# Mixture of experts after a scan and an attention layer: the issue order of the down projections of expert pairs 0 to 2

### What is the reference?

```python
logits = flat @ router_w.T                     # flat: 512 x 64
probs = softmax(logits)
topk_probs, topk_idx = top_k(probs, 2)         # normalised, spread to gates (512 x 8)
h1 = einsum('nc,ehc->neh', flat, w1)           # "up": H = 682
h3 = einsum('nc,ehc->neh', flat, w3)           # "up"
h = silu(h1) * h3                              # "glu"
y = einsum('neh,ech->nec', h, w2)              # "down"
out = einsum('ne,nec->nc', gates, y)
```

### Which lines change?

The first three down groups of pairs 0, 1 and 2 are no longer issued behind step 7 of their own pair. All six are issued behind step 1 of the next pair. Pair 3 keeps its two runs of three. TensorE does the same products, and nothing changes on the other engines.

```diff
@@ -1176,13 +1176,14 @@
                     if pair == 0 and s == 1:
                         router()
                     if pair and s == 1:
-                        for j in range(GROUPS // 2, GROUPS):
+                        for j in range(GROUPS):
                             downs(pair - 1, j)
                     if s == 7:
                         if pair:
                             turn_pair(pair - 1)
-                        for j in range(GROUPS // 2):
-                            downs(pair, j)
+                        if pair == PAIRS - 1:
+                            for j in range(GROUPS // 2):
+                                downs(pair, j)
             for j in range(GROUPS // 2, GROUPS):
                 downs(PAIRS - 1, j)
```

### What does the profiler show before the change?

How to read it: one execution, slowest core, us unless ns; L and a number is a source line. 1 busy time by engine, 2 the same in 40 slices (tenths; PEclk the granted TensorE clock), 3 DMA queues, 4 the chain that set the end, 5 groups by cost and what they waited for, 6 DMA issues and landing times.

```text
span 211.9 us, 2562 instructions
## 1 busy us (share of the span) xinstructions
PE 197.5 (93%) x749; PEld 85.8 (40%) x749; DVE 163.8 (77%) x268; ACT 137.0 (65%) x249; POOL 97.1 (46%) x117
## 2 busy tenths in 40 slices
PE   5798999999999989799999879989999999999992
PEld 1433444463335434353434326846333333333331
DVE  5381899999999999999999976575575953843843
ACT  3345899998979889989888803545863352442531
POOL 7842676779889877998888840000000000000000
PEclk9999999999999999999999999999999999999999
DMA  5519898440354474365555200000000000000000
GB/s 149 121 40 231 147 215 169 167 133 0 84 154 162 137 253 141 129 208 171 201 186 182 96 0 0 0 0 3 0 0 0 2 3 0 0 0 0 3 2 25
DMA packets 16421, 18.61 MB, mean 88 GB/s; under 512 B 8037, under 2 KB 9510, under 8 KB 16406
## 3 DMA queue, kind: packets, MB, share of 16 engines
q1 hardware_dynamic: 16230, 18.34, 31.4%
q10 hardware_dynamic: 176, 0.10, 0.2%
HBM read 18.21 MB, written 0.23 MB: 87 GB/s over the span
## 4 chain that ended last, share of the span: by engine, by line
PE 62%; POOL 23%; issue 7%; DVE 3%; DMA 2%; POOLq 1%; SPq 1%; ACT 0%; DVEq 0%
POOL rings L395 22%; PE ps L1144 19%; PE ps L924 11%; PE ps L1159 10%; DMA w_xp<-xproj_dram 2%; PE ps L1043 2%; PE ps L949 2%; PE ps L891 2%; PE ps L966 2%; PE ps L852 1%; PE ps L878 1%; PE ps L873 1%; PE ps L910 1%; PE ps L1166 1%; PE ps L1039 1%
## 5 line engine op out<-in xcount | busy, mean ns | idle before, releaser
L666 DVE TENSOR_TENSOR_SCAN rings<-rings,ps 128x512 f32<-128x512 f32 x64 | 75.0, 1203 | 0.4
L924 PE MATMUL ps<-rings,ident 128*128 128x512 f32 x128 | 68.1, 614 | 5.5 <-POOL rings L395 4.9
L395 POOL TENSOR_TENSOR rings<-rings,cr 128x512 f32<-128x512 f32 x47 | 58.8, 1270 | 10.3 <-DVE rings L666 10.2
L823 DVE TENSOR_TENSOR rings<-ps,si 128x512 f32<-128x512 f32 (+1 forms) x44 | 30.4, 691 | 25.3 <-ACT si L570 24.4
L570 ACT ACTIVATE si<-ps 128x512 f32<-128x512 f32 (+1 forms) x44 | 26.3, 597 | 32.8 <-PE ps L1144 32.5
L485 ACT ACTIVATE rings<-delta,a_neg 128x510 f32<-128x510 f32 x64 | 43.8, 711 | 5.6 <-DVE rings L666 5.5
L1144 PE MATMUL ps<-fd,wup 64*128 64x512 f32 (+1 forms) x176 | 41.5, 607 | 0.6 <-DVE fd L758 0.5
L656 DVE TENSOR_TENSOR ps<-ps,du 128x512 f32<-128x512 f32 x48 | 31.9, 677 | 0.9 <-PE ps L1043 0.6
L924 PEld LDWEIGHTS ps<-rings,ident 128*128 128x128 f32 x128 | 21.2, 189 | 27.1 <-POOL rings L395 23.0
L1144 PEld LDWEIGHTS ps<-fd,wup 64*128 64x128 f32 (+1 forms) x176 | 15.9, 182 | 24.5 <-issue 14.1
L395 POOL TENSOR_TENSOR rings<-rings 128x512 f32<-128x512 f32 x16 | 20.2, 1273 | 7.3 <-DVE rings L666 6.0
(11 more groups left out here) (196 smaller groups left out, 178.0 us busy)
## 6 DMA issues: line engine op xcount, KB each, us to landing
cr<-c_rows SPq DMA_DIRECT2D x48, 256.0 KB, 3.3
wup<-w_up_dram SPq DMA_DIRECT2D x8, 341.0 KB, 4.9
wdn<-w_down_dram SPq DMA_DIRECT2D x4, 160.0 KB
wdn<-w_down_dram SPq DMA_DIRECT2D x4, 128.0 KB
w_conv<-conv_w_dram SPq DMA_DIRECT2D x1, 384.0 KB, 4.5
xc<-x_chan_dram SPq DMA_DIRECT2D x2, 128.0 KB, 3.9
w_conv<-conv_w_dram SPq DMA_DIRECT2D x1, 192.0 KB, 3.8
xg<-x_grp_dram SPq DMA_DIRECT2D x1, 128.0 KB, 2.9
```

The costliest lines, as they stand in the source:

```text
L395: nc.gpsimd.tensor_tensor(hc[:, q], hs[:, q], cr[:, row_slot(n)] if k else cs[:, q], ALU.mult).then_inc(weighted, 1)
L666: nc.vector.tensor_tensor_scan(hs[:, q, :], da[:, q].rearrange("p b l -> p (b l)"), driven(q), 0.0, ALU.mult, ALU.add).then_inc(scanned, 1)
L823: nc.vector.tensor_tensor(gated[0:rows, S % GATED, :], ps[0:rows, BANK_H + 2 * (S % 3) + 1, :], si[0:rows, S % 2, :], ALU.mult).then_inc(g ...
L924: nc.tensor.matmul(ps[:, BANK_Y, :], ident[:], hc[:, q % BODY, :], start=False, stop=last_state).then_inc(y_ready if last_state else summe ...
```

### What were the times without the change?

| | before |
|---|---|
| device time, median of 2 runs | 214.5 us |
| device time of the profiled execution | 213.63 us |
| span of its trace | 211.9 us |
| TensorE matmuls, busy | 197.5 us (93%) x749 |
| VectorE, busy | 163.8 us (77%) x268 |
| ScalarE, busy | 137.0 us (65%) x249 |
| L1144, up products, busy | 41.5 us x176 instructions |
| L1159, down products, busy | 22.4 us x96 instructions |
| L570, silu on ScalarE, mean of one | 597 ns |
| L823, glu on VectorE, mean of one | 691 ns |
| granted clock of TensorE, 139 to 212 us | 1.00 |

### What was predicted before the run?

TensorE was taken to bound the experts, so the change could only add or remove waits. Terms 2.4 + 0.6 + 0.3 - 0.3 made +3.0 us, so 217.5 us, in a range of 216.0 to 219.3.

### What happened to the run time?

Change in run time: +1.2%.

| | before | changed |
|---|---|---|
| device time, median | 213.67 us (10 runs, 213.15 to 214.96) | 216.65 us (11 runs, 214.25 to 219.02) |
| ratio | 1 | 1.0119, 95% interval 1.0081 to 1.0157 |
| device time of the profiled execution | 213.63 us | 217.28 us |
| span of its trace | 211.9 us | 215.5 us |
| TensorE matmuls, busy | 197.5 us | 197.7 us |

The ratio makes 2.5 us more, between 1.7 and 3.4, so the kernel is slower, by less than 2%. It is taken from the fast executions alone, which leaves out the two longest of the eleven (218.18 and 219.02 us, over 1.5% above the fastest); the medians, of all, are 2.98 us apart. The work of TensorE is the same; the expert stage (the last row, which is used from here on) is 2.94 us longer.

The account below looks back on a forecast made before the run.

Parts of the forecast that it names:

- TensorE bounds the experts, and only waits can change: Expert stage: up and down runs follow without a gap, matmuls keep number and size, so only waits come or go.
- Pair 0, +2.4 net of what was paid already: Pair 0 without downs behind step 7: ScalarE's table loads and exponential stall TensorE, then softmax operations; net +2.4 us.
- a stall of 2.2 us at step 11: Pair 0: TensorE finishes step 10 by about 153.0 us, then waits for step 8's glu until about 155.2: 2.2 us.
- 0.4 more at step 12: Pair 0: three softmax operations behind step 8's glu hold up the next glu and so step 12, about 0.4 us.
- less 0.2: Pair 0: about 0.2 us is paid already, as five steps took 4.93 us where 0.90 each makes 4.5.
- The chain through silu and glu: Pair 0: ScalarE's second load ends at 153.84 us; 0.60 silu and 0.69 glu follow, to about 155.2.
- Pairs 1 and 2, 0.6 and 0.3 from the two operations of `add_pair`: Behind step 7: `add_pair`, done in 1.41 us, loses its cushion; stalls of 0.6 us in pair 1, 0.3 in pair 2.
- Three switches between down and up fewer save 0.1 each, 0.3 in all: TensorE in the expert stage: three fewer down/up switches save perhaps 0.1 us each, 0.3 off the sum.
- The strongest way to no slowdown: Down run of 5.6 us lets VectorE catch up, waits vanish, table-load stall is much shorter; ends near 214.4 us.
- the waits of 0.2 and 0.4 us in the ups of pairs 0 and 1: Waits TensorE already pays in pairs 0 and 1, which vanish in the no-slowdown case; 0.2 and 0.4 us.
- The prediction's mechanism: Three down groups behind step 7, 2.80 us needing no new glu, are a cushion hiding ScalarE's loads and `add_pair`.
- 3.5 us on the waits: Stalls counted: 2.2 and 0.4 us in pair 0, 0.6 in pair 1, 0.3 in pair 2.

### Why the prediction came out as it did

The prediction said 217.5 us, 3.0 more than 214.5, in a range of 216.0 to 219.3; the medians are 216.65 us against 213.67. The ratio of 1.0119 (1.0081 to 1.0157) makes 2.5 us more, the medians are 2.98 us apart, and in the traces the expert stage grew by 2.94 us, from 64.98 to 67.92. The prediction started from the median of two runs before, 0.8 us above the later one of ten.

The main cause is ScalarE's two function table loads behind step 7 of pair 0. In the kernel before, the three down groups issued there kept TensorE at work for 2.8 us from 150.28 us on, while ScalarE loaded, took the exponential and loaded again, from 151.01 to 153.84 us. Without them TensorE makes the ups of steps 8 to 10 and stands for 2.39 us, until VectorE's product (glu) of step 8 is done. The experiments close this from both sides. With pair 0 alone put back into two runs the stage was 65.68 us, so that pair 0 holds 2.24 of the 2.94 us. Taking the table loads out of the changed kernel (a copy stood in for the exponential, so that its gates are not the softmax's) shortened pair 0 by 2.59 us (20.53 to 17.94), and taking them out of the kernel before changed nothing (18.29 both times).

Point by point:

- *TensorE bounds the experts, and only waits can change.* So it was: its busy time was 197.5 us before and 197.7 after, and the added time is in gaps ended by VectorE's glu.
- *Pair 0, +2.4 net of what was paid already: a stall of 2.2 us at step 11, 0.4 more at step 12, less 0.2.* Measured: a gap of 2.39 us, then two steps of ups in 2.29 us where two without a wait take 1.99, so 0.30. The chain through silu and glu was right in its parts; counted from the end of the second load to the next up product, it took 1.48 us (154.53 to 156.01), with some 0.15 us between engines that the sum left out. Pair 0 grew by 2.24 us.
- *Pairs 1 and 2, 0.6 and 0.3 from the two operations of `add_pair`.* Measured as gaps: 0.51 and 0.20 us. With the additions moved to where TensorE has its long down run, pairs 1 and 2 were 0.71 and 0.37 us shorter. Less 0.03 lost in pair 3, that is 1.05 us against 0.9 predicted. A gap is not the whole price: the five steps of ups with the gap of 0.51 us took 5.27 us to the next downs (169.90 to 175.17), those without it 4.56 (170.15 to 174.71).
- *Three switches between down and up fewer save 0.1 each, 0.3 in all.* This term was too small. A joined run of six groups holds TensorE for 5.30 us from its start to the next ups, two runs of three for 2 x 2.73, so that a pair saves 0.16 us, and three pairs 0.46 to 0.48. With both waits taken away as well, the kernel of joined runs was 0.71 us shorter in the stage than the one before, 0.35 of it in pair 0, 0.22 in pair 1 and 0.17 in pair 2, with 0.03 lost in pair 3; its ratio to before is 0.9964 (0.9932 to 0.9997). The other part lies in the ups behind step 7 (0.20, 0.06 and 0.06 us in pairs 0, 1 and 2). The 0.20 in pair 0 is what the prediction took off as paid already.
- *The strongest way to no slowdown: the long run lets VectorE catch up, the waits of 0.2 and 0.4 us in the ups of pairs 0 and 1 vanish, and the stall at the table loads is much shorter.* The 0.2 can be had, but only with the table loads gone. The 0.4 did not move: the first six steps of ups behind the downs of pair 0 take 5.85 us before and changed, and 5.84 with both causes away. And the stall was 2.39 us, since a down run behind the loads cannot pay for a gap that ScalarE makes ahead of it.

The terms add up: 2.59 for the table loads and 1.05 for the additions, less 0.71 for the joined runs, is 2.93 us, against 2.94 measured. This agreement is no proof: each term is the difference of two kernels on the way from the changed one to the one before, so that the sum comes out nearly by itself. What it does show is that the two causes do not depend on each other: moving the additions was worth 1.05 us with the table loads in place and 1.06 without them (65.33 to 64.27). The prediction's mechanism was right and its sizes were near. That its sum came within 0.1 us is in part luck: it put 3.5 us on the waits and took off 0.2 and 0.3, and the kernels show 3.64 and 0.71, two errors that nearly cancel. By pairs it had, with 0.1 of gain in each, 2.3, 0.5 and 0.2, and the traces have 2.24, 0.50 and 0.20.

A page of the Trainium skill bears on the largest term. "ScalarE: Activation LUTs", section "What ACT_TABLE_LOAD costs", gives about 1283 ns for the load and about 1380 ns of drain with it, 2.66 us for a switch. The trace agrees with the load, 1.28 us, and not with the sum: the exponential starts 0.01 us after the first load ends, and the silu 0.01 us after the second, so that both loads and the exponential took 2.83 us together. By the page's figure for two switches, 5.3 us, the gap would have been at least some 2.5 us longer, an estimate; the measurement decides.

### What carries over to other kernels?

Work that an engine has in hand, and that needs nothing from the others, is a cushion. Before it is moved, ask for each engine that feeds this one what it does in that stretch beside its share of the pipeline, and compare that with the depth of the buffers: here three PSUM slots let TensorE run on for about 2.7 us (three steps of ups), while ScalarE was away for 2.8 us, with a silu and a glu to follow before a slot was free. A cost that is hidden in full (0.01 us for two table loads before) can come out at its whole length (2.59 us, where two loads take 1.28 each) through a change in an engine that does not issue it. Joining the runs was worth 0.7 us, but only in a kernel without the table loads and with the additions moved. Whether moving the loads to the long down run gives the same was not tested.

### What did the runs show of the hardware?

In one of three profiles with the gap of 2.39 us, the one with the additions moved, TensorE was busy without a pause ahead of the gap, its granted clock fell to 0.50 in the gap, at about 154.8 us, and stayed there until about 158.2 us. Of the two levels, 2.4 and 1.2 GHz, that is the lower one; two steps of ups took 3.54 us in place of 2.29. In the two profiles of the changed kernel it stayed at 1.00 through the same gap. "TensorE: Matmul & The Clock Gate" of the Trainium skill, in "Part 1: The HAM clock gate", has the clock in one of two states and nothing between, and this trace agrees: the windows of one microsecond behind the gap show 0.50, then 1.00, and only those in which it turned show another value (0.88 and 0.91). A gap of that length can thus cost half as much again (1.25 us on 2.39) in single executions; which of them pay it, and whether the changed kernel does so at all, is not settled here.

ScalarE's table load took 1.28 us each time, and the ACTIVATE behind it began 0.01 us later, in both places of the changed kernel. With work of 2.8 us at hand on TensorE the two loads cost 0.01 us, and without it 2.59 us.
